# Order of work at the seam between attention and feed-forward: first gate product, weight transposes, ScalarE copies and one load of x

### What is the reference?

```python
x = x + attn_a(layernorm(x))          # causal, 16 heads of 16
x = x + ffn(layernorm(x))
x = x + attn_b(layernorm(x))          # rope; local window 128, every 64th key and query global
x = x + ffn(layernorm(x))

def fp4_linear(x, w):                  # blocks of 16 along the last dim, E2M1 grid
    return einsum('bsk,nk->bsn', fp4_quant_dequant(x), fp4_quant_dequant(w))

def ffn(x):                            # both with the same weights, 256 -> 704 -> 256
    h = silu(fp4_linear(x, w_gate)) * fp4_linear(x, w_up)
    return fp4_linear(h, w_down)
```

### Which lines change?

The first `gate` product of each feed moves out of step 4 into attention's scheduled part, after all of attention's exp work, and the six transposes of w_down are ordered behind it, in another pair of banks. For this `turn x` of tile 0 now comes before `turn o` of tile 3. In every feed step ScalarE copies the transposed x (`xqT`) ahead of the normalisation (`xn`). The second pair of x tiles is loaded by ScalarE's DMA queue; before, all four pairs went by SyncE's.

```diff
-TURN_BANKS = (2, 6)
+WIDE_BANKS, DOWN_BANKS = (2, 6), (7, 6)
...
-    "act": (("silu", UP_), ("onT", TURN_O), ("h mag", QUANT_H), ("xn", PROJ), ("xqT", TURN_X), ("x mag", SCALE_X),
+    "act": (("silu", UP_), ("onT", TURN_O), ("h mag", QUANT_H), ("xqT", TURN_X), ("xn", PROJ), ("x mag", SCALE_X),
...
+FIRST_PE_STEP = ("turn o", TURN_O), ("up", UP_), ("turn on", TURN_O), ("proj", PROJ), ("turn x", TURN_X)
...
-        put("pe", "turn o", r, 350, *there, ("act", "onT", r - 1), ("act", "xqT", r - TURN_X - 1))
+        put("pe", "turn o", r, 350, *there, ("act", "onT", r - 1), ("act", "xqT", r - TURN_X))
...
-        put("pe", "turn x", r, 200, ("pool", "xq", r), ("act", "onT", step))
+        put("pe", "turn x", r, 200, ("pool", "xq", r), ("act", "onT", step - 1))
         put("act", "xqT", r, 350, ("pe", "turn x", r))
+
+    put("pe", "gate", 0, 3500, ("act", "xqT", 0))
+    key = ("pe", "feed gate", 0, 0)
+    eng, cost, after, rank, line = t[key]
+    t[key] = eng, cost, after + [k for k, task in t.items() if k[0] == "act" and task[4] == "e"], (
+        NQ - 1 + 0.01 * TURN_X, "turn o", TURN_X + 1), line
...
+            [("act", "out", NQ - 1, 1)] if i == WIDE_TURNS else []) + (
...
+    eng, cost, after, rank, line = t["pe", "feed gate", 0, 0]
+    t["pe", "feed gate", 0, 0] = eng, cost, after + [("dve", "wcopy", 0, WIDE_TURNS - 1)], rank, line
...
+            if i == WIDE_TURNS:
+
+                pe.wait_ge(s["out_done"], 2 * NQ)
...
-            need(pe, s["xq_copied"], k.t - TURN_X)
+            if k.r == TURN_X:
+                pe.wait_ge(s["xq_copied"], before + 1)
+            else:
+                need(pe, s["xq_copied"], k.t - TURN_X)
...
-            pe.wait_ge(s["onT_copied"], before + min(NT, k.r + TURN_X + 1))
+            pe.wait_ge(s["onT_copied"], before + (TURN_X if k.r == 0 else min(NT, k.r + TURN_X + 1)))
...
-                pe.wait_ge(weights.copied, len(weights.turns))
+                pe.wait_ge(weights.copied, WIDE_TURNS)
...
+            if k.r == 0:
+                pe.wait_ge(weights.copied, len(weights.turns))
...
-                for kind, lag in order:
+                for kind, lag in FIRST_PE_STEP if order is FEED_ORDER["pe"] and n == FILL_STEPS else order:
...
-                load_x(0)
+                load_x(sp, 0)
                 sp.dma_start(ident[:, :], ident_d).then_inc(ident_loaded, 16)
-                load_x(1)
                 sp.dma_start(w_sb[:, :, 0:2 * D], A_wv[:, :, 0:2 * D]).then_inc(w_qk_loaded, 16)
...
             def _(act):
+                load_x(act, 1)
                 project_A.scalar(act)
```

More of the change, by code:

```diff
@@ L204, in scale_back, with turn @@
                                      ALU.mult).then_inc(self.rounded[k], 1)
-    def turn(self, pe, i, banks):
+    def turn(self, pe, i):
         k, starts, cw, _ = self.turns[i]
+        banks = DOWN_BANKS if k == "d" else WIDE_BANKS
         pe.wait_ge(self.rounded[k], 4)
@@ L214, in turn, with copy_turned @@
         ins.then_inc(self.turned, 1)
-    def copy_turned(self, dve, i, banks):
+    def copy_turned(self, dve, i):
         k, starts, cw, dst = self.turns[i]
+        banks = DOWN_BANKS if k == "d" else WIDE_BANKS
         dve.wait_ge(self.turned, i + 1)
@@ L234, in part @@
         for s in range(first, last):
-            self.step(lambda lag, s=s: Tile(s - lag, self.before) if 0 <= s - lag < self.count else None)
-TURN_BANKS = (2, 6)
+            self.step(s, lambda lag, s=s: Tile(s - lag, self.before) if 0 <= s - lag < self.count else None)
+WIDE_BANKS, DOWN_BANKS = (2, 6), (7, 6)
 STORED_A = 2 * 16
@@ L1057, in dense_tasks @@
     return t
-N_TURNS = 2 * 3 + len(F_CHUNKS)
+WIDE_TURNS = 2 * 3
+N_TURNS = WIDE_TURNS + len(F_CHUNKS)
 HALF_THERE_A = [("dve", "turn", NQ - 1, 1), ("act", "out", NQ - 1, 0)]
@@ L1247, in vector @@
                   "woff": lambda n, _: weights.round_off(dve, W_KEYS[n]),
-                  "wcopy": lambda _, i: weights.copy_turned(dve, i, TURN_BANKS)} | feed.pieces("dve", dve)
+                  "wcopy": lambda _, i: weights.copy_turned(dve, i)} | feed.pieces("dve", dve)
         for kind, n, i in DENSE_PLAN["dve"]:
@@ L1315, in turn_weights @@
                 pe.wait_ge(s["out_done"], 2 * NQ - 1)
-            weights.turn(pe, i, TURN_BANKS)
+            if i == WIDE_TURNS:
+                pe.wait_ge(s["out_done"], 2 * NQ)
+            weights.turn(pe, i)
         pieces = {"max": lambda n, i: max_unit(pe, n, i), "turn": lambda n, c: turn_max(pe, n, c), "exp": exp_unit, "pv": pv,
@@ L2195, in program, with step @@
             pieces = make(eng)
-            def step(at):
-                for kind, lag in order:
+            def step(n, at):
+                for kind, lag in FIRST_PE_STEP if order is FEED_ORDER["pe"] and n == FILL_STEPS else order:
                     if (k := at(lag)):
@@ L2336, in build, with load_x @@
                                        kfix_d, qfix_d, gfix_d, Room(nc, "aB", space + FILL_ROOM, end), feed_B)
+        def load_x(eng, m):
+            eng.dma_start(x_sb[:, 2 * m:2 * m + 2, :],
+                          xf[2 * m * P:(2 * m + 2) * P].rearrange("(a p) d -> p a d", p=P)).then_inc(x_loaded[m], 16)
         with nc.Block() as block:
@@ L2340, in _ @@
             def _(sp):
[L2341 to L2344, removed]
                 A_wv = A_w.rearrange("(c p) n -> p c n", p=P)
-                load_x(0)
+                load_x(sp, 0)
                 sp.dma_start(ident[:, :], ident_d).then_inc(ident_loaded, 16)
-                load_x(1)
                 sp.dma_start(w_sb[:, :, 0:2 * D], A_wv[:, :, 0:2 * D]).then_inc(w_qk_loaded, 16)
-                load_x(2)
+                load_x(sp, 2)
                 sp.dma_start(b_col[:, :], A_bcol).then_inc(b_col_loaded, 16)
-                load_x(3)
+                load_x(sp, 3)
                 sp.dma_start(w_sb[:, :, 2 * D:3 * D], A_wv[:, :, 2 * D:3 * D]).then_inc(w_v_loaded, 16)
```

### What does the profiler show before the change?

One profiled execution on the slowest core, in us unless ns is written; L12 is line 12 of the kernel. 1 busy time (PEld: TensorE's weight loads), 2 busy tenths in 40 slices (PEclk: granted clock), 3 DMA queues, 4 the chain that ended last, 5 costly groups with the idle time before them and its releaser, 6 DMA issues.

```text
span 480.2 us, 8780 instructions; the slowest of 8 cores (474.8 to 480.2 us)
## 1 busy us (share of the span) xinstructions
PE 430.6 (90%) x3286; PEld 255.6 (53%) x3286; DVE 360.5 (75%) x752; ACT 227.7 (47%) x441; POOL 169.8 (35%) x227
## 2 busy tenths in 40 slices
PE   1997979999999899789999994899999959889997
PEld 1554423443433446567777563567564436567775
DVE  4358798999999596899898793757772364999882
ACT  3621506678587684333334642253666732334331
POOL 1654200213525442244223445034544821343221
PEclk9988779999999999999999987699999997999999
DMA  6437824020200303100000157773000000000001
GB/s 184 137 93 211 199 68 109 2 64 2 61 2 1 128 1 131 28 0 1 1 2 0 60 160 202 200 193 76 3 3 3 1 0 3 0 0 12 22 12 44
DMA packets 23490, 29.07 MB, mean 61 GB/s; under 512 B 5256, under 2 KB 20104, under 8 KB 22744
## 3 DMA queue, kind: packets, MB, share of 16 engines
q1 hardware_dynamic: 14696, 21.89, 17.2%
q10 hardware_dynamic: 8752, 6.62, 4.5%
HBM read 20.14 MB, written 6.59 MB: 56 GB/s over the span
## 4 chain that ended last, share of the span: by engine, by line
PE 74%; DVE 8%; issue 6%; DMA 4%; ACT 3%; POOL 2%; SPq 1%; ACTq 0%; POOLq 0%
PE bank L1137 22%; PE bank L2112 14%; PE bank L1732 14%; PE bank L2186 8%; PE bank L792 4%; DVE aA_nmax L1180 3%; PE bank L2141 3%; PE bank L2171 2%; PE bank L2125 2%; DMA x_sb<-x 1%; PE bank L802 1%; PE bank L560 1%; ACT aA_prob L1261 1%; PE bank L1805 1%; DMA qk_qk<-aA_rows 1%
## 5 line engine op out<-in xcount | busy, mean ns | idle before, releaser
L1261 ACT ACTIVATE aA_prob<-bank 128x512 f32<-128x512 f32 (+1 forms) x152 | 77.1, 582 | 50.8 <-PE bank L1137 50.5
L1180 DVE TENSOR_REDUCE aA_nmax<-bank 128x1 f32<-128x512 f32 (+3 forms) x152 | 90.9, 652 | 13.0 <-PE bank L1137 12.6
L1137 PE MATMUL bank<-qk_qk 99*128 99x512 bf16 (+7 forms) x384 | 91.7, 347 | 6.9 <-DVE aA_nmax L1180 3.6
L1137 PEld LDWEIGHTS bank<-qk_qk 96*128 96x128 bf16 (+1 forms) x384 | 34.8, 101 | 63.4 <-DVE aA_nmax L1180 31.6
L1732 PE MATMUL bank<-qk_qk 96*32 96x160 bf16 (+7 forms) x784 | 45.0, 257 | 0.5 <-ACT aB_prob L1690 0.2
L1226 POOL TENSOR_SCALAR_AFFINE_SELECT aA_prob<-aA_prob 128x512 f32<-128x512 f32 x32 | 20.4, 647 | 70.6 <-ACT aA_prob L1261 70.6
L1137 PE MATMUL bank<-aA_prob,vq 128*32 128x512 f32 (+3 forms) x384 | 40.9, 498 | 0.7 <-POOL aA_prob L1226 0.7
L1690 ACT ACTIVATE aB_prob<-bank 128x512 f32<-128x512 f32 (+1 forms) x64 | 33.2, 574 | 17.3 <-PE bank L1732 17.0
L1732 PEld LDWEIGHTS bank<-qk_qk 96*32 96x32 bf16 (+3 forms) x784 | 27.6, 108 | 19.0 <-issue 8.4
L1574 POOL TENSOR_SCALAR_AFFINE_SELECT aB_prob<-aB_prob 128x512 f32<-128x512 f32 x32 | 20.3, 635 | 37.5 <-ACT aB_prob L1690 37.5
L1594 DVE TENSOR_REDUCE aB_nnear<-bank 128x3 f32<-128x480 f32 (+1 forms) x44 | 26.0, 635 | 9.1 <-PE bank L1732 9.0
(11 more groups left out here) (217 smaller groups left out, 855.0 us busy)
## 6 DMA issues: line engine op xcount, KB each, us to landing
qk_qk<-parts_A SPq DMA_DIRECT2D x36, 128.0 KB, 3.3
qk_qk<-parts_B SPq DMA_DIRECT2D x36, 128.0 KB, 3.0
parts_B<-pB_part ACTq DMA_DIRECT2D x10, 256.0 KB, 3.2
qk_qk<-pA_part SPq DMA_DIRECT2D x24, 64.0 KB, 2.0
parts_A<-pA_part ACTq DMA_DIRECT2D x4, 384.0 KB, 5.4
pB_tab<-rope_d SPq DMA_DIRECT2D x1, 1536.0 KB, 9.7
qk_qk<-parts_B SPq DMA_DIRECT2D x24, 64.0 KB, 2.9
x_sb<-x SPq DMA_DIRECT2D x4, 256.0 KB, 6.9
```

Source lines behind the costliest of these rows:

```text
L1137: return nc.tensor.matmul(out, lhsT, rhs, start=start, stop=True, skip_group_check=True)
L1180: nc.vector.tensor_reduce(dst, src, AX.X, ALU.max, negate=True).then_inc(s["m_taken"], 1)
L1261: nc.scalar.activation(dst, src, ACT.Exp, scale=SCALE).then_inc(s["e_taken"], 1)
```

### How long did it take before?

| what | value |
|---|---|
| median of 3 runs | 482.78 us (481.89 to 538.26) |
| profiled execution, own time | 481.91 us |
| its span, slowest core (3) | 480.2 us; all cores 474.8 to 480.2 us |
| busy TensorE, VectorE, ScalarE, GpSimd | 90%, 75%, 47%, 35% |
| chain that ended last | TensorE 74%, VectorE 8%, issue 6%, DMA 4%, ScalarE 3% |

### Faster or slower?

The kernel needs nearly the same time, 0.31% less.

The changed kernel takes 480.55 us, median of 20 runs; the kernel before takes 482.22 us in the same comparison. Some executions fall in a slower state, in which the cores of one die show a lower granted clock, and the ratios leave these out (without them the kernel before takes 482.04 us). The ratio is 0.9969 with a 95% interval of 0.9958 to 0.998: about 1.5 us faster, where 6.5 us were forecast. The profiled execution has a span of 479.6 us, against 480.2 us before.

A forecast was written before the change was run, and what follows sets the result against it. TensorE was taken to bound both feeds, and short chains over the other engines the seams. The terms -2.0 - 2.0 - 3.5 + 1.0 gave -6.5 us, so 476.3 us, 8 times in 10 between 471 and 481.

The forecast's parts named there:

- the earlier load of x: Start: VectorE's statistics of the second x pair wait 2.70 us for its load; some 2 us earlier gives -2.0 us.
- ScalarE's copy order: Feed steps: xqT about 0.5 us earlier for `turn o`; steps 5 and 6 gain nothing; -1.0 us a feed, -2.0 us.
- gate at seam B: Attention B into feed B: tile 0's gate starts at 391.5, not 396.97, in TensorE's idle time; -3.5 us.
- gate at seam A: Attention A into feed A: TensorE hardly idle, gate swaps with w_down transposes, `turn o` 3 waits for its copy; +1.0 us.

### Why was the prediction right in B and wrong in A?

The prediction added four terms to -6.5 us: the earlier load of x -2.0, ScalarE's copy order -2.0, gate at seam B -3.5, gate at seam A +1.0. The kernel became 1.5 us faster (ratio 0.9969, 0.9958 to 0.998). The main cause of the difference is seam A: moving the first gate product into attention A cost 3.6 us in feed A, where 1.0 us was forecast.

The names: in each step of a feed TensorE transposes a tile of attention's output (`turn o`), transposes it again once VectorE has normalised it (`turn on`), multiplies it by the output weights (`proj`), and runs the `gate` and `up` products of an older tile. From proj follows a chain over the other engines: the sum with x (x1), its variance and shift, and the normalisation on ScalarE (xn). Steps are numbered by their `turn o`, and times of stretches are means over the eight cores of one profiled execution.

- **Gate early in attention A: forecast +1.0 us, measured +3.6 us. This step failed.** It said that TensorE has hardly any idle time there, so that gate "only changes places with the w_down transposes". With gate put back in its old place in A alone, and all the rest of the change kept, the kernel took 475.24 us in place of 480.55 us (ratios to the kernel before 0.9868 and 0.9969), and feed A's stretch from the first to the last `turn o` 49.29 us in place of 52.86 us (49.3 in place of 54.94 us on the slowest core). Three things make up these 3.6 us:
  - 1.48 us in step 5. With gate gone from step 4, its order became turn o, up, turn on, proj, turn x. Proj was followed by the 2.4 us of up before, in which VectorE and GpSimd did x1, variance and most of shift. Now it is nearly last, x1 starts 0.7 us ahead of `turn o` 5 in place of 3.6 us, and this chain delays the next step. With proj put ahead of up again the step took 8.01 us in place of 9.49 us. The prediction read no order inside step 4 at all.
  - 1.2 us around the w_down transposes. They used to stand between attention's last products and filled gaps; behind gate they run alone and wait 0.72 us for attention's last output and 0.39 and 0.28 us for their own copies. The prediction said that they had filled this time and would wait for the output; what it did not see is that without other products between them they wait for their own copies wherever they stand. With gate moved behind attention's last products the 0.72 us vanished, but the stretch shortened by only 0.13 us, and 0.91 us of waits were left.
  - About 0.9 us, the rest of the mean, from the clock: four of eight cores ran products of feed A at 1.2 GHz for a while (on the slowest core up in 3.64 us, gate in 4.22 us, in place of 2.53). With gate in its old place no core did. It happens at two places, and each goes with its own wait. Behind the 1.39 us of waits around the w_down transposes two cores slowed; with gate behind attention's last products, which takes 0.72 us of them away, none did. Behind the 2.37 us wait of step 5 four cores slowed; with proj ahead of up, which leaves a wait of 1.34 us, none did there, though three did at the first place. Each count is from one execution, so this points to the waits and does not prove them.
- **Gate early in attention B: forecast -3.5 us, measured -3.1 us** (45.42 us with the copy order alone, 42.33 us with the early gate in B besides). Right, and for the reason given: TensorE waited there for other engines, so the product moved into idle time, and in the changed kernel it ran at full clock on six of eight cores (2.53 us, against 4.23 to 4.86 us before). The late proj lengthens step 5 here too, by 1.48 us; at full clock putting it ahead of up gives only 0.4 us net, as step 4 then grows by 1.0 us, 0.81 us of it a wait of `turn on`.
- **Copy order: forecast -2.0 us, measured alone 1.7 us** (ratio 0.9964). In feed A it is 1.05 us, as forecast. The reason was half right. The forecast had steps 5 and 6 set by VectorE, whose reciprocal comes after its own queue. That much holds: the reciprocal came 1.33 us behind `turn o` 6 before and 1.81 us with the new order. Yet step 5 gave 0.48 us, since it ends when `turn o` 6 starts, and that waits for the copy and not for the reciprocal. Only step 6 gave nothing.
- **Load of x: forecast -2.0 us, measured alone 1.3 us** at the first product with the projection weights, and 1.4 us by the ratio (0.9972). In the changed kernel the second pair landed 1.9 us earlier (5.33 in place of 7.23 us), as forecast, and came to hold nothing up. But the first pair now landed later, its statistics began at 4.91 us in place of 3.79 us, and these lead the chain; the second pair's follow at 5.99 in place of 7.26 us. The forecast had put the first pair's delay at nothing. The Trainium skill says in its page DMA: Bandwidth & Descriptors, section Issuing engines are not separate DMA queues, that transfers started by different engines run on the same 16 DMA engines and interleave. The trace agrees: issued together at 0.81 us, the two pairs landed 0.3 to 0.6 us apart on every core.
- **A term that was not in the sum:** from the last `turn o` of A to the first of B the changed kernel takes 1.1 us more (166.05 against 164.99 us). At the start of attention B the first four transposes of `aB_pg` took 0.65 to 1.12 us before, by core, and 0.98 to 1.12 us after: more cores at the low clock. The kernel with the copy order alone, or with the load alone, shows 166.0 and 166.3 us as well, so it is there without the early gate. What causes it stays open; each figure is from one execution.

Without the term for seam A the sum is -7.5 us, and the kernel with gate left in its old place in A came 6.4 us ahead of the kernel before (ratio 0.9868): the load, the copy order and seam B each gave a little less than forecast, and seam A is the one term that was off by more than its size.

### What carries over to other kernels?

Moving a product forward pays where its engine waits, and costs where the engine is full: there it takes the place of small work that filled gaps, and that work then runs alone with its waits bare. Before such a move, write down the new order of the step that it leaves, too: what followed the product that starts the longest chain over the other engines hid that chain. The same edit in two places is two changes, and each wants its own row of idle time.

### What did the runs show of the hardware?

- Two loads of 256 KB started together on two queues: on the mean of eight cores the first landed 1.1 us later than when it started 1 us ahead of the other (statistics from 4.91 in place of 3.79 us), the second 1.9 us earlier (5.33 in place of 7.23 us). The weight load behind them was issued 0.5 us earlier too, so its part in this is not told apart.
- TensorE's clock fell behind waits of 0.72 us and less in one place, and behind one of 2.37 us in another. In the changed kernel on the slowest core, TensorE was busy 2.62 of the 4 us from 184 us, with waits of 0.72, 0.39 and 0.28 us, and in the next 4 us the granted clock was 0.57 (0.50 from 189 to 191 us, the level of 1.2 GHz). The rows are from TensorE's busy time by stretch; the columns are us, length, busy (count), granted clock, DMA share, GB/s:

```profile
184.00:188.00 4.00, 2.62 (x29) 1.00 0.15 40
188.00:192.00 4.00, 4.00 (x14) 0.57 0.93 319
...
200.00:204.00 4.00, 1.97 (x8) 1.00 0.00 0
204.00:208.00 4.00, 3.67 (x11) 0.66 0.00 0
```

- Other cores of the same execution had the same waits and kept 1.00 (cores 3, 4, 6 and 7 over the whole stretch). So the clock adds a spread of 3.0 us to feed A's stretch (51.97 to 54.94 us over the cores), where the same stretch with gate in its old place differs by 0.02 us.
